# A causal convolution over 288 instead of 320 columns, and a multiplication by q over two blocks per call

## What was changed

The convolution leaves out the first 32 of its 320 columns; the second copy of those pairs is read from the 32 columns that stay. One PSUM tensor of four banks replaces four, so that VectorE's calls can span two blocks. `multiply_q` takes a pair of blocks (`half`) in three calls: 384 elements (shifts 3 to 1), 128 elements (shift 4, read twice in runs of 32) and 512 elements (the other order). `z_ready` counts pairs, so its waits count half as far. In VectorE's order the multiplication of the first pair of head 0 moves behind the scales of g, the mean and variance of the next tile move behind that pair, and the residual behind both pairs of head 0; the first pair of head 1 moves behind `largest_centred`, and its second pair stands behind the fold.

```diff
     CH8 = HD * B
     EXT = CH8 + HALF * B
     NPR = (HALF + 1) * CH8
+
+    SKIP = HALF * B
     ROW = CH8 + (HALF - 1) * B
     ZS = HALF * CH8 + HALF * ROW
     FOLD = 2 * CH8 + 2 * ROW
...
         b1_cols = sb("b1_cols", [P, INNER // P])
         b1_parts = sb("b1_parts_sb", [P, 3, INNER // P], BF16)
-        ps_y = [stack.enter_context(nc.psum_tensor(f"ps_y{i}", [P, L], F32)) for i in range(LB)]
+        ps_y_all = stack.enter_context(nc.psum_tensor("ps_y", [P, LB * L], F32))
+        ps_y = [ps_y_all[:, lb * L:(lb + 1) * L] for lb in range(LB)]
         ps_t = stack.enter_context(nc.psum_tensor("ps_t", [P, L], F32))
         ps_b = stack.enter_context(nc.psum_tensor("ps_b", [P, 2 * L], BF16))
         ps_f = [stack.enter_context(nc.psum_tensor(f"ps_f{i}", [P, L], F32)) for i in range(2)]
...
                         pe.wait_ge(c_squared, t + 1)
                     if head == 1 or not (isinstance(j, int) and t == 0):
-                        pe.wait_ge(z_ready, 2 * LB * t + head * LB + lb - LB + 1)
+                        pe.wait_ge(z_ready, LB * t + 2 * head + lb // 2 - 1)
                     for mb in range(lb + 1):
                         at = (LB - 1 - (lb - mb)) * P
-                        last = nc.tensor.matmul(ps_y[lb][:, 0:NPR], band[p][:, head, at:at + P],
-                                                prod[p][:, mb, head, :], start=(mb == 0), stop=(mb == lb))
+                        last = nc.tensor.matmul(ps_y[lb][:, SKIP:NPR], band[p][:, head, at:at + P],
+                                                prod[p][:, mb, head, SKIP:], start=(mb == 0), stop=(mb == lb))
                     last.then_inc(conv_ready, 1)
             def turn_attention(j, p, others):
...
                 dve.wait_ge(mv1_step, 2 * j + p + 1)
                 v.tensor_scalar(var1[p][:], mv1[p][:, 1:2], 1e-5, None, ALU.add).then_inc(mv1_ready, 1)
-            def make_shift1(j, p):
-
+            def make_shift1(j, p, after_stats2):
+
+                if after_stats2:
+                    dve.wait_ge(stats2_ready, 2 * j + p - 1)
                 dve.wait_ge(rstd1_ready, 2 * j + p + 1)
                 v.tensor_scalar(shift1[p][:], mv1[p][:, 0:1], rstd1[p][:], -1.0, ALU.mult, ALU.mult
                                 ).then_inc(shift1_ready, 1)
-            def multiply_q(j, p, head, blocks, parts=range(2), prepare=False, first=False):
+            def multiply_q(j, p, head, half, parts=range(2), prepare=False):
                 t = 2 * j + p
                 if prepare:
                     dve.wait_ge(stats1_ready, t + 2)
-                if first:
-                    dve.wait_ge(stats2_ready, t)
-                for lb in blocks:
-                    at = (head * LB + lb) * ZS
-                    q_at = (lb * 2 + head) * EXT
-                    if 0 in parts:
-                        if head == 0 and lb == 0:
-                            dve.wait_ge(q_t_ready, t + 1)
-                        dve.wait_ge(conv_ready, 2 * LB * t + head * LB + lb + 1)
-                        v.tensor_tensor(view(z, at, [[CH8, HALF], [1, CH8]]),
-                                        view(ps_y[lb], 0, [[CH8, HALF], [1, CH8]]),
-                                        view(q_ext[p], q_at, [[B, HALF], [1, CH8]]), ALU.mult)
-                    if 1 in parts:
-                        v.tensor_tensor(view(z, at + HALF * CH8, [[ROW + B, HALF], [1, CH8]]),
-                                        view(ps_y[lb], CH8, [[CH8, HALF], [1, CH8]]),
-                                        view(q_ext[p], q_at + HALF * B, [[0, HALF], [1, CH8]]),
-                                        ALU.mult).then_inc(z_ready, 1)
+                at = (head * LB + 2 * half) * ZS
+                q_at = (4 * half + head) * EXT
+                y_at = 2 * half * L
+                if 0 in parts:
+                    if head == 0 and half == 0:
+                        dve.wait_ge(q_t_ready, t + 1)
+                    dve.wait_ge(conv_ready, 2 * LB * t + head * LB + 2 * half + 2)
+                    v.tensor_tensor(view(z, at + CH8, [[ZS, 2], [CH8, HALF - 1], [1, CH8]]),
+                                    view(ps_y_all, y_at + CH8, [[L, 2], [CH8, HALF - 1], [1, CH8]]),
+                                    view(q_ext[p], q_at + B, [[2 * EXT, 2], [B, HALF - 1], [1, CH8]]), ALU.mult)
+                    v.tensor_tensor(view(z, at, [[ZS, 2], [SKIP, 2], [1, SKIP]]),
+                                    view(ps_y_all, y_at + SKIP, [[L, 2], [0, 2], [1, SKIP]]),
+                                    view(q_ext[p], q_at, [[2 * EXT, 2], [SKIP, 2], [1, SKIP]]), ALU.mult)
+                if 1 in parts:
+                    v.tensor_tensor(view(z, at + HALF * CH8, [[ZS, 2], [ROW + B, HALF], [1, CH8]]),
+                                    view(ps_y_all, y_at + CH8, [[L, 2], [CH8, HALF], [1, CH8]]),
+                                    view(q_ext[p], q_at + HALF * B, [[2 * EXT, 2], [0, HALF], [1, CH8]]),
+                                    ALU.mult).then_inc(z_ready, 1)
             def fold(j, p, head, reuse):
                 t = 2 * j + p
-                dve.wait_ge(z_ready, 2 * LB * t + (head + 1) * LB)
+                dve.wait_ge(z_ready, LB * t + 2 * head + 2)
                 if reuse:
                     dve.wait_ge(attn_ready, 2 * t + head - 1)
                 second, first = fold_rows(head)
...
             dve.wait_ge(c_t_ready, 2)
             v.tensor_tensor(*products_of(0, 0), ALU.mult).then_inc(prod_ready[0], 1)
-            make_shift1(0, 0)
+            make_shift1(0, 0, False)
             clear_slots(0)
             def split_b1():
...
                     variance1(*nxt)
                     clear_slots(1)
                     dve.wait_ge(z_cleared, 2)
-                if convolve:
-                    multiply_q(*now, 0, range(0, 1), prepare=prepare)
-                if prepare and start > 0:
-                    mean1(*nxt)
                 if second:
                     largest_of_g(*two_)
-                if prepare and start > 0:
-                    variance1(*nxt)
                 if start == 0:
                     sum_weights(1)
                 if second:
                     scale_g(*two_)
                 if convolve:
-                    multiply_q(*now, 0, range(1, 2))
+                    multiply_q(*now, 0, 0, prepare=prepare)
+                if prepare and start > 0:
+                    mean1(*nxt)
+                    variance1(*nxt)
                 if start == 1:
                     sum_weights(11)
                 if start < 2:
                     place_weights(range(0, 1) if start == 0 else range(10, 12))
                 if start == 0:
                     split_b1()
-                if convolve:
-                    multiply_q(*now, 0, range(2, 3))
                 if start == 1:
                     residual(*one, False)
                     stats2(*one)
...
                     sum_weights(3)
                 if start == 1:
-                    multiply_q(*now, 0, range(3, LB))
+                    multiply_q(*now, 0, 1)
                     place_weights(range(14, 16))
                     total_of_weights()
                     largest_centred(*one)
+                if start == 1:
+                    mean_of_weights()
+                if convolve and start != 1:
+                    multiply_q(*now, 0, 1)
                 if first and start != 1:
                     residual(*one, start > 2)
-                if start == 1:
-                    mean_of_weights()
-
-                if convolve and start != 1:
-                    multiply_q(*now, 0, range(3, LB), parts=range(0, 1))
-                if first and start != 1:
                     stats2(*one)
-                if convolve and start != 1:
-                    multiply_q(*now, 0, range(3, LB), parts=range(1, 2), first=first)
+                if prepare:
+                    make_shift1(*nxt, first and start != 1)
                 if first and start != 1:
                     variance2(*one)
-                if prepare:
-                    make_shift1(*nxt)
                 if start == 0:
                     place_weights(range(3, 5))
                     sum_weights(5)
-                if convolve:
-                    multiply_q(*now, 1, range(0, 1))
                 if first and start != 1:
                     largest_centred(*one)
                 if first:
-                    multiply_q(*now, 1, range(1, 2), parts=range(0, 1))
+                    multiply_q(*now, 1, 0, parts=range(0, 1))
                     largest_of_tokens(*one)
-                    multiply_q(*now, 1, range(1, 2), parts=range(1, 2))
+                    multiply_q(*now, 1, 0, parts=range(1, 2))
                     scale_tokens(*one)
                 else:
-                    multiply_q(*now, 1, range(1, 2))
+                    multiply_q(*now, 1, 0)
                 if start == 0:
                     place_weights(range(5, 7))
                     sum_weights(7)
```

(21 more changed lines are left out.)

## The program it belongs to

```python
# x, ctx: (8, 256, 512); L = 512; heads of 8 rows; LN = layer norm over the last axis
kv  = einsum('bhil,bhjl->bijhl', ctx_, ctx_)          # all pairs (i, j) of a head's 8 rows
y   = causal_convolution(kv, ssm_kernel[h]) + kv * D[h]
att = einsum('bijhl,bhil->bjhl', y, LN(x)_)           # q = LN(x)
x   = x + att
# bit_linear: RMS norm, rounding to 8 bits by the largest value of a token, sign weights
h   = gelu(bit_linear(LN(x), w1, b1))                 # 512 -> 2048
out = x + bit_linear(h, w2, b2)                       # 2048 -> 512
```

## The kernel as it stood

| what | number |
|---|---|
| three runs | 386.57, 387.56 and 766.69 us, median 387.56 us |
| the profiled execution | 387.13 us, its span 385.2 us |
| mean granted TensorE clock | 0.987 of full speed |
| busy over the span | TensorE 92%, VectorE 77%, ScalarE 70%, GpSimd 53% |
| busy in 20 us from 220 us | TensorE 19.95, VectorE 15.93, ScalarE 14.66, GpSimd 11.61 us |
| TensorE, convolution (L461) | 640 passes, 187.7 us busy |
| VectorE, multiplication by q (L1067 and L1071) | 256 calls, 106.7 us busy |
| one round, placing of tokens (L1164) to the next | 204.06 to 225.18 us, 21.12 us |
| mean and variance of the next tile (L1040, L1044) | 212.25 to 212.87 us in one round |

### Profiler output for the unedited kernel

How to read it: one execution, slowest core, us unless ns; L and a number is a source line. 1 busy time by engine, 2 the same in 40 slices (tenths; PEclk the granted TensorE clock), 3 DMA queues, 4 the chain that set the end, 5 groups by cost and what they waited for, 6 DMA issues and landing times. The chain is left out here.

```text
span 385.2 us, 6813 instructions
## 1 busy us (share of the span) xinstructions
PE 353.9 (92%) x1844; PEld 224.5 (58%) x1874; DVE 298.0 (77%) x811; ACT 267.8 (70%) x527; POOL 205.6 (53%) x235
## 2 busy tenths in 40 slices
PE   1896879999999999999999999999999999999395
PEld 0564656666565757666665657575666656564142
DVE  4799897878787787868787878878697878787662
ACT  3786968587767767685877676776858776756461
POOL 5601825557394747466574848474655648446210
PEclk9999899999999999999999999999999999999789
DMA  7979780311314140503123131305041111010002
GB/s 189 279 232 330 235 229 2 84 54 58 111 54 111 43 122 0 161 3 114 51 60 103 54 109 46 118 3 158 2 119 44 54 55 54 2 28 19 9 2 54
DMA packets 18019, 34.23 MB, mean 89 GB/s; under 512 B 2441, under 2 KB 2441, under 8 KB 18002
## 3 DMA queue, kind: packets, MB, share of 16 engines
q1 hardware_dynamic: 18002, 34.03, 30.6%
HBM read 29.73 MB, written 4.29 MB: 88 GB/s over the span
## 5 line engine op out<-in xcount | busy, mean ns | idle before, releaser
L461 PE MATMUL ps_y<-prod,band 128*128 128x320 f32 x640 | 187.7, 440 | 0.3 <-DMA band<-kern_reversed 0.3
L461 PEld LDWEIGHTS ps_y<-prod,band 128*128 128x128 f32 x640 | 119.2, 193 | 43.8 <-issue 1.6
L923 POOL TENSOR_TENSOR prod<-c_ext 128x1024 f32<-128x1024 f32 x31 | 72.6, 2364 | 2.7 <-ACT c_ext L693 2.7
L1171 DVE TENSOR_REDUCE gmaxs<-g 128x1 f32<-128x512 f32 x60 | 41.0, 686 | 30.0 <-ACT g L782 30.0
L504 PE MATMUL ps_f<-w1s,xq_t 128*128 128x512 bf16 x225 | 60.8, 380 | 2.2 <-DVE xq_t L1164 1.4
L1067 DVE TENSOR_TENSOR z<-ps_y,q_ext 128x256 f32<-128x256 f32 x128 | 53.4, 417 | 5.6 <-PE ps_y L461 4.7
L1071 DVE TENSOR_TENSOR z<-ps_y,q_ext 128x256 f32<-128x256 f32 x128 | 53.3, 416 | 0.5
L534 PE MATMUL ps_f<-w2s,gq_t 128*128 128x512 bf16 x210 | 52.2, 379 | 0.7
L816 ACT ACTIVATE gq_t<-ps_b 128x1024 bf16<-128x1024 int16 x28 | 28.7, 1024 | 32.6 <-PE ps_b L522 32.6
L950 POOL TENSOR_TENSOR folded_head<-folded_head 128x96 f32<-128x96 f32 x31 | 12.1, 391 | 70.7 <-DVE folded_head L1090 69.5
L782 ACT ACTIVATE g<-ps_f,unit 128x512 f32<-128x512 f32 x60 | 41.2, 687 | 5.6 <-PE ps_f L508 5.6
(11 more groups left out here) (140 smaller groups left out, 542.3 us busy)
## 6 DMA issues: line engine op xcount, KB each, us to landing
band<-kern_reversed SPq DMA_DIRECT2D x32, 256.0 KB, 3.8
c_in<-in_ctx SPq DMA_DIRECT2D x16, 256.0 KB, 3.9
x_in<-in_x SPq DMA_DIRECT2D x16, 256.0 KB, 3.5
g<-in_L_ffn_w SPq DMA_DIRECT2D x8, 512.0 KB, 5.1
x_res<-in_x SPq DMA_DIRECT2D x16, 256.0 KB, 3.5
out<-y_out SPq DMA_DIRECT2D x16, 256.0 KB, 3.2
y_out<-in_L_ffn_w SPq DMA_DIRECT2D x4, 512.0 KB, 5.8
gq_t<-in_L_ffn_w SPq DMA_DIRECT2D x4, 512.0 KB, 5.7
```

Of the source, the lines that this page charges most:

```text
L461: last = nc.tensor.matmul(ps_y[lb][:, 0:NPR], band[p][:, head, at:at + P], prod[p][:, mb, head, :], start=(mb == 0), stop=(mb == lb))
L923: pe_.tensor_tensor(*products_of(p, half), ALU.mult).then_inc(prod_ready[half], 1)
L1171: v.tensor_reduce(gmaxs[p][:, n:n + 1], g[:, n * L:(n + 1) * L], AX.X, ALU.max, apply_absolute_value=True).then_inc(gmaxs_ready, 1)
```

## Measured

Change in run time: +1.0%.

The changed kernel takes 390.37 us (median of 6 runs, 389.24 to 393.24), the kernel before 386.75 us in the same comparison: ratio of the means 1.0102, 95% interval 1.0058 to 1.0146. One execution of the kernel before took 766.69 us and is left out of the ratio. The changed kernel is 1.0% slower, a difference clear of the noise though within 2%.

A forecast was written before the change was run, and what follows sets the result against it. The loop from VectorE's late variance through GpSimd's products to the tokens was to bound rounds at 21.1 to 21.3 us, eating the convolution's gain; start and last tile win back 1 to 3 us: 387 us, 379.5 to 392 in 8 of 10.

The forecast's parts named there:

- the loop that eats the gain: VectorE's late variance delays GpSimd's products, power and the placing of tokens; round 21.1 to 21.3 us against 21.12.
- its first step: VectorE: first pair after the scales of g (213.05), 1.27 + 0.35 us, puts the variance at 214.65 instead of 212.87.
- The estimates of VectorE's new calls: VectorE's three calls for a pair of blocks: 0.47, 0.20 and 0.60 us back to back, against 1.33 before.
- the worth of the columns where TensorE sets the pace: TensorE's convolution: about 1.1 us less per round; were TensorE still to set the pace, 14 rounds give 15 us: 372 us.
- the start and the last tile win back 1 to 3 us: Outside the steady rounds, the kernel's start and last tile were to gain 1 to 3 us.
- slow calls with runs of 32: VectorE's runs-of-32 call costs as much as one of 256: 0.5 us more per round, 395 us; over 2% slower: 0.08.

## Review

### Why the prediction was partly right and missed the sign

**The main cause.** The change is 3.6 us slower, although its shorter convolution is worth 14 us by itself (373.2 us against 387.0 when it alone is changed). The mean and variance of the next tile were put behind a whole pair of blocks in VectorE's order. GpSimd gets the variance late, its 4.7 us of products and the power behind them end late, VectorE waits 0.60 us for that power in each round, and TensorE waits 0.61 us for VectorE's tokens. With these two small calls and the wait that they need put back ahead of the scales of g, and nothing else changed, the kernel took 376.7 us instead of 390.4. Moving GpSimd's power ahead of its second product, and its addition of the bias b2 behind its sums of the heads, brought 380.7 us and left VectorE's order alone.

**Right in mechanism, short in size: the loop that eats the gain.** The prediction followed the late variance through GpSimd's products to the placing of the tokens and forecast a round longer by 0.17 us. The mean of 14 rounds is 21.07 us before and 21.24 after, also 0.17 us longer, but to the hundredth that is luck. The rounds that prepare a next tile are 0.23 us longer, 21.36 us, just above the forecast 21.1 to 21.3; the one round without is 0.87 us shorter and brings the mean down. The sum was short at its first step. It began the pair of blocks at the start of the last scale of g; in the trace the pair begins 0.27 us after that start. Counted from that start, the products were forecast 2.20 us later and came 2.50 us later, the tokens were scaled after 7.79 us instead of 7.55 and placed after 12.51 instead of 12.30. (The 4.55 us from scaling to placing before are 4.60 in the rows, 225.18 - 220.11 - 0.47.) The estimates of VectorE's new calls, 0.47, 0.20 and 0.60 us, are the distances between their starts in the trace of the changed kernel.

**Right: the worth of the columns where TensorE sets the pace.** It named 372 us for that case; the shorter convolution alone took 373.2 us. And with all 320 columns put back into the changed kernel the time was 390.6 us: there the columns do not count.

**Wrong: "the start and the last tile win back 1 to 3 us".** This term turned a sum that was slower by 2.4 us (14 x 0.17 on the 387.56 us on record before, 389.9 us) into a forecast of 387 us, no slower than before. No row carried it. At the end 0.3 us came back and not 1 to 3: the round without a next tile was 0.87 us shorter (19.77 instead of 20.64), the last one 0.54 us longer (12.28 instead of 11.74). In the start no gain is shown. The profiled execution reached its first placing of tokens 3.4 us later than the kernel before (59.71 against 56.35); three other kernels with the same VectorE calls up to there reached it at 54.8 to 56.1 us, each in one execution, so neither a gain nor a loss in the start can be put down to the change. Of the 3.6 us, the 14 rounds (2.3) and the last round (0.5) explain 2.9; the remaining 0.7 us lies within the spread of the changed kernel's runs (389.2 to 393.2 us) and stays open.

**Not what I feared: slow calls with runs of 32.** The call of 128 elements in runs of 32 took 0.28 us, 0.20 to the next start.

**A theory that looked wrong and wasn't.** With GpSimd's power moved alone the time stayed at 391.1 us, which by itself speaks for VectorE's own chain as the limit. The trace showed VectorE's wait gone and a fold (its sum of two parts of z) of 1.67 us instead of 0.88 in its place, beside GpSimd's addition of b2; with that addition moved out of the fold's way the time fell to 380.7 us.

### What to carry to other kernels

Before an engine's calls are merged and moved, follow the small results among them: a mean and variance of 0.35 us, put behind 1.3 us of multiplications, cost this kernel 13.6 us, because another engine had 4.7 us of work behind it in the loop that sets the round. A gain on the busiest engine counts only as long as that engine sets the round: the same 32 columns were worth 14 us in one order of VectorE's calls and nothing in another. When an experiment takes a wait away and the time stays, look in its trace for the wait or the longer call that took its place before the theory is dropped.

The Trainium skill (Perfetto Trace Analysis, "Identifying the Most-Contended Engine") warns that the busy share of matmuls is not a good measure of how close TensorE is to its roofline. No run here measures a roofline. What the traces do show is that the busy share did not tell which engine set the round: in the new order TensorE was busy for 19.91 of 20 us from 200 us with 320 columns and for 19.06 with 288, and the steady rounds took 21.34 and 21.36 us.

### What the runs showed of the hardware

VectorE's fold, which reads two operands from SBUF, took 1.67 us instead of 0.88 when it started 0.37 us into a GpSimd addition of 1.28 us that also reads SBUF (in the kernel with GpSimd's power alone moved). Among the groups of that run the fold has a mean of 1,204 ns over 31 calls, in the changed kernel 881:

```profile
L1089 DVE TENSOR_TENSOR folded_head<-z 128x704 f32<-128x704 f32 x31 | 37.3, 1204 | 0.0
```

The other traces hold more such meetings, also with other GpSimd calls that read SBUF:

| kernel | GpSimd call: what it had left at the fold's start, us | fold longer by, us |
|---|---|---|
| shorter convolution alone | last sum of a head: 0.25 | 0.12 |
| before | last sum of a head: 0.35 | 0.23 |
| shorter convolution alone | last sum of a head: 0.61 | 0.48 |
| power alone moved | addition of b2: 0.91 | 0.79 |
| mean put back, tokens ahead of the last pair | addition to the output: 0.99 | 0.86 |

In all 32 folds of these traces that started with 0.15 us or more of such a call to go, the fold was longer by that rest less 0.12 to 0.14 us.

In the kernel with the power alone moved, VectorE's multiplications, which read one operand from PSUM, lie beside GpSimd's products and keep their length (0.55 and 0.28 us). The Trainium skill (SBUF — State Buffer, "Who interferes with whom") says that a VectorE instruction with two SBUF inputs contends with a GpSimd instruction that reads SBUF, and that one with at most one such input, outside the two-port modes, does not. The Trainium skill (SBUF — State Buffer, "Summary: rules for kernel authors") adds that the second of the two to be issued is blocked until the first has finished. Both observations agree with it.

The convolution's passes cost what their columns say: twenty took 5.55 us with 320 columns and 5.02 us with 288, a ratio of 0.905 against 0.9. VectorE's calls over two banks of PSUM cost no more than their elements: 552 ns for 384 elements and 681 for 512, both over two banks, against 417 for 256 in one bank.
